# Moving query jobs, output products, weight pieces and scan-stage work to other slots in a decoder layer on one core

## What was changed

In the last group the fourth query job goes from slot 4 to slot 10 and the sum of its squares from slot 5 to slot 11; heads 0 and 1 of tile 0's output product go into slots 13 and 15; the first expert's weight pieces go from slots 5 to 8 into slots 12 and 13, and the last output weights' pieces from slots 11 to 15 into slots 9 and 10. At the end of the attention the remaining products, the transposes of x and half of o_low are in another order, and the first two bias additions of the experts stand ahead of the router. Ahead of the first scores two query heads are computed instead of three; the third goes into slot 2. In the scan GpSimd computes rk ahead of the step's first product and the low part of the keys one product earlier, and the key transposes are issued in another order.

```diff
+WO_LAST = (13, 15)
+A_LAST, B_LAST = (12, 12, 13, 13), (9, 10, 10, 10)
+Q_LAST, SS_LAST = {2: 2, 10: 3}, {3: 2, 11: 3}
 Q_NEXT, Q_THIS = {10: 0, 14: 1}, {2: 2, 4: 3}
 SS_NEXT, SS_THIS = {12: 0, 15: 1}, {3: 2, 5: 3}
 A_AT, B_AT = (5, 6, 7, 8), (11, 12, 14, 15)
+SS_FIRST = {1: 1, 3: 2, 5: 3}
...
             turn_k(0, 0)
             turn_k(0, 1)
-            for c in range(NCH):
-                next_b(c)
+            next_b(0)
+            turn_k(1, 1)
+            next_b(1)
             turn_k(1, 0)
+            next_b(2)
+            next_b(3)
             next_c(0)
-            turn_k(1, 1)
...
             for j in range(2, CT - 1):
+                turn_k(j, 1)
                 turn_k(j, 0)
-                turn_k(j, 1)
...
             for j in range(1, STEPS):
-                if j > 1:
-                    k_low(j - 2)
                 if j < STEPS - 1:
                     u_of(j + 1)
-                ahead(j + 1, 0)
                 if j > 1:
                     rk_of(j - 1)
-                ahead(j + 1, 1)
+                ahead(j + 1, 0, 1)
                 pair_add(j)
...
-                ahead(j + 1, 2, 3)
-            k_low(CT - 2)
+                ahead(j + 1, 2)
+                k_low(j - 1)
+                ahead(j + 1, 3)
...
             def slot(g, s, ph, first=False, final=False):          # GpSimd
-                if s in SS_THIS:
-                    cq_of((g, SS_THIS[s]))
+                this = SS_FIRST if first else SS_LAST if final else SS_THIS
+                if s in this:
+                    cq_of((g, this[s]))
...
-                for c, at in enumerate(A_FIRST if first else A_AT):
+                for c, at in enumerate(A_FIRST if first else A_LAST if final else A_AT):
                     if s == at:
                         w_piece(0, g + 1, c, (S["q_mm"], 4 * g + 4) if c == 0 else None)
-                if s in B_AT:
-                    w_piece(1, g, B_AT.index(s), (S["wo_mm"], 4 * g) if s == B_AT[0] and not first else None)
+                for c, at in enumerate(B_LAST if final else B_AT):
+                    if s == at:
+                        w_piece(1, g, c, (S["wo_mm"], 4 * g) if c == 0 and not first else None)
...
             stats(2)                                               # VectorE
+            o_low_half(1)
             apply_norm(2)
-            o_low_half(1)
             xT_low(2)
...
+            dve.wait_ge(S["ld_be"], 16)
+            bias(0, 0, 0, first=True)
+            bias(0, 0, 1, first=True)
             dve.wait_ge(S["const_ready"], 4 + NE)
...
+                job = Q_LAST if final else Q_THIS                  # TensorE
+                if s in job:
+                    if first and s == 2:
+                        pe.wait_ge(S["v_lo"], 2 * (CT + TT))
+                    pe.wait_ge(S["q_lo"], 4 * g + job[s])
+                    if final and job[s] == 3:
+                        pe.wait_ge(S["wo_add"], 4 * g)
+                    q_job(g, job[s])
...
+                if final and s in WO_LAST:
+                    if s == WO_LAST[0]:
+                        pe.wait_ge(S["q_lo"], 4 * g + 4)
+                    wo_job(g, 0, heads=(WO_LAST.index(s),))
...
             ss_job(0, 0, q0b[0])
-            pe.wait_ge(S["v_lo"], 2 * (CT + TT))
-            q_job(0, 2, q0b[2])
-            pe.wait_ge(S["q_lo"], 2)
-            ss_job(0, 1, q0b[1])
...
             pe.wait_ge(S["exp_done"], END - 1)
-            for t in (0, 1):
-                wo_job(KVH - 1, t, fbank[t], (0, 1))
+            wo_job(KVH - 1, 1, fbank[1], (0, 1))
             values(KVH, 2)
             values(KVH, 3)
+            for t in (0, 1):
+                wo_job(KVH - 1, t, (PG, fbank[1])[t], (2,))
+            for t in (0, 1):
+                wo_job(KVH - 1, t, (PG, fbank[1])[t], (3,))
+            values(KVH, 4)
+            values(KVH, 5)
             pe.wait_ge(S["exp_done"], END)
             for t in (2, 3):
-                wo_job(KVH - 1, t, fbank[t], (0, 1))
-            for h in (2, 3):
-                for t in (0, 1):
-                    wo_job(KVH - 1, t, fbank[t], (h,))
-            values(KVH, 4)
-            values(KVH, 5)
-            for t in (2, 3):
-                wo_job(KVH - 1, t, fbank[t], (2,))
+                wo_job(KVH - 1, t, fbank[t], (0, 1, 2))
+            xT_transpose(2)
             pe.wait_ge(S["o_lo"], 4 * KVH + 1)
             for t in (2, 3):
                 wo_job(KVH - 1, t, fbank[t], (3,))
-            xT_transpose(2)
```

More of the change, by code:

```diff
@@ L202, in decoder_layer @@
         xtb = [kvp[0:2], ptb, ptb, [PO[:, :], PG[:, :]]]
-        q0b = [PTT[:, 0:512], PTT[:, 512:1024], PO[:, :]]
+        q0b = [PTT[:, 0:512], PTT[:, 512:1024]]
         fbank = [PS[0][:, 0:512], PS[0][:, 512:1024], PS[1][:, 0:512], PS[1][:, 512:1024]]
@@ L498, in cq_of @@
                 pool.tensor_tensor(cq[:, h, :], ssq[:, h, :], half[:, 0:TT], ALU.pow).then_inc(S["cq_done"], 1)
-            for h in range(2):
-                cq_of((0, h))
+            cq_of((0, 0))
             def slot(g, s, ph, first=False, final=False):
-                if s in SS_THIS:
-                    cq_of((g, SS_THIS[s]))
+                this = SS_FIRST if first else SS_LAST if final else SS_THIS
+                if s in this:
+                    cq_of((g, this[s]))
                 if s in SS_NEXT and not final:
                     cq_of((g + 1, SS_NEXT[s]))
-                for c, at in enumerate(A_FIRST if first else A_AT):
+                for c, at in enumerate(A_FIRST if first else A_LAST if final else A_AT):
                     if s == at:
                         w_piece(0, g + 1, c, (S["q_mm"], 4 * g + 4) if c == 0 else None)
-                if s in B_AT:
-                    w_piece(1, g, B_AT.index(s), (S["wo_mm"], 4 * g) if s == B_AT[0] and not first else None)
+                for c, at in enumerate(B_LAST if final else B_AT):
+                    if s == at:
+                        w_piece(1, g, c, (S["wo_mm"], 4 * g) if c == 0 and not first else None)
             for s in range(SLOTS):
@@ L745, in slot @@
                 act.wait_ge(S["negb_done"], n + 1)
-                if s in SS_THIS:
-                    act.wait_ge(S["ss_read"], 4 * g + SS_THIS[s] + 1)
+                this = SS_FIRST if first else SS_LAST if final else SS_THIS
+                if s in this:
+                    act.wait_ge(S["ss_read"], 4 * g + this[s] + 1)
                 if s in SS_NEXT and not final:
@@ L756, in slot @@
                     p_high(g, s, first)
-                if s + 1 in Q_THIS and not (first and s + 1 == 2):
-                    q_evac(g, Q_THIS[s + 1])
+                job = Q_LAST if final else Q_THIS
+                if s + 1 in job:
+                    q_evac(g, job[s + 1])
                 if s + 1 in Q_NEXT and not final:
@@ L762, in _ @@
             act.wait_ge(S["kv_mm"], 4 * (CT + TT))
-            for h in range(GRP - 1):
+            for h in range(2):
                 q_evac(0, h, q0b[h], first=True)
@@ L1014, in slot @@
                     recip(n, s)
-                if s in SS_THIS:
-                    ss_evac(g, SS_THIS[s], ring(ph + s)[3])
+                this = SS_FIRST if first else SS_LAST if final else SS_THIS
+                if s in this:
+                    ss_evac(g, this[s], ring(ph + s)[3])
                 if s in SS_NEXT and not final:
@@ L1030, in slot @@
                     wo_add(g - 1, WO_AT.index(s + 1))
-                if s + 1 in Q_THIS and not (first and s + 1 == 2):
-                    q_low(g, Q_THIS[s + 1])
+                job = Q_LAST if final else Q_THIS
+                if s + 1 in job:
+                    q_low(g, job[s + 1])
                 if s + 1 in Q_NEXT and not final:
@@ L1036, in _ @@
             dve.wait_ge(S["kv_mm"], 4 * (CT + TT))
-            for h in range(GRP - 1):
+            for h in range(2):
                 q_low(0, h, q0b[h])
-                if h:
-                    ss_evac(0, h - 1, q0b[h - 1])
+            ss_evac(0, 0, q0b[0])
             for s in range(SLOTS):
@@ L1059, in _ @@
             o_low_half(0)
-            wo_add(KVH - 1, 0, fbank[0])
+            wo_add(KVH - 1, 0)
             wo_add(KVH - 1, 1, fbank[1])
@@ L1072, in _, with bias @@
             xT_low(3)
+            def bias(ep, u, t, first=False):
+                J = 8 * ep + 4 * u + t
+                dve.wait_ge(S["f_mm"], J + 1)
+                if not (first and u == 0 and t < 2):
+                    dve.wait_ge(S["relu_done"], J - 1)
+                dve.tensor_tensor(zb[t % 2], fbank[t], be_s[:, 2 * ep + u, :], ALU.add).then_inc(S["z_done"], 1)
+            dve.wait_ge(S["ld_be"], 16)
+            bias(0, 0, 0, first=True)
+            bias(0, 0, 1, first=True)
             dve.wait_ge(S["const_ready"], 4 + NE)
@@ L1094, in _ @@
             dve.tensor_tensor(wsel[:, :, :], wsel[:, :, :], wtmp[:, :, :], ALU.add).then_inc(S["lg_w"], 1)
[L1095 to L1102, removed]
             def gather(J, t):
@@ L1109, in _ @@
```

(26 more changed lines are left out.)

## The computation

```python
def layer(x, ctx):
    x = layernorm(x + scan(x))          # h = exp(dt*A)*h + dt*B*x ; y = sum(C*h) + D*x ; 16 states, 512 channels
    # 32 query heads, 8 key/value heads of 128; keys and values over concat(ctx, x): 768 rows per batch
    q, k = rms_norm(x @ Wq, qn), rms_norm(kv @ Wk, kn)
    p = softmax(q @ k.T / sqrt(128))
    x = layernorm(x + (p @ (kv @ Wv)) @ Wo)
    y_all = relu(einsum('bsd,edh->bseh', x, W_e) + b_e)
    return layernorm(x + take(y_all, top_k(x @ W_gate + b_gate, 2)).mean(axis=2))
```

## Baseline

| | before |
|---|---|
| median of 3 runs | 803.12 us (802.12 to 803.8) |
| the profiled execution's own time | 802.14 us |
| its span in the profile | 800.3 us |
| TensorE (PE) busy | 742.8 us, 93% |
| VectorE (DVE) busy | 585.7 us, 73% |
| ScalarE (ACT) busy | 480.5 us, 60% |
| GpSimd (POOL) busy | 384.0 us, 48% |
| mean granted TensorE clock | 0.975 |

### Profiler output for the unedited kernel

One profiled execution on the slowest core, in us unless ns is written; L12 is line 12 of the kernel. 1 busy time (PEld: TensorE's weight loads), 2 busy tenths in 40 slices (PEclk: granted clock), 3 DMA queues, 4 the chain that ended last, 5 costly groups with the idle time before them and its releaser, 6 DMA issues.

```text
span 800.3 us, 14897 instructions
## 1 busy us (share of the span) xinstructions
PE 742.8 (93%) x5576; PEld 464.3 (58%) x5576; DVE 585.7 (73%) x969; ACT 480.5 (60%) x1082; POOL 384.0 (48%) x346
## 2 busy tenths in 40 slices
PE   5489899999998999999999999999999998889995
PEld 2155555665446666676765766766666666544442
DVE  4989799984246886776876876876877868367665
ACT  4876788765456775675775774765766757223221
POOL 2799989934205325315315324432452354057781
PEclk8699899999999999999999999999999999999998
DMA  7802621225346988697686886984985887712211
GB/s 227 363 1 53 159 79 27 28 53 132 54 111 159 145 180 159 121 177 144 139 159 126 158 170 115 177 163 92 193 162 102 171 170 143 160 53 72 93 45 52
DMA packets 246452, 101.85 MB, mean 127 GB/s; under 512 B 230048, under 2 KB 230112, under 8 KB 245488
## 3 DMA queue, kind: packets, MB, share of 16 engines
q1 hardware_dynamic: 244432, 100.76, 58.4%
q10 hardware_dynamic: 1952, 0.19, 0.2%
HBM read 43.18 MB, written 1.11 MB: 55 GB/s over the span
## 4 chain that ended last, share of the span: by engine, by line
PE 40%; DVE 20%; ACT 7%; issue 3%; DMA 1%; POOL 0%; POOLq 0%; DVEq 0%; ACTq 0%
PE SR L1462 9%; PE POG L1314 9%; DVE mx L1012 7%; PE POG L1355 6%; PE POG L1291 5%; DVE RA L992 4%; PE SR L1329 4%; DVE RB L992 2%; DVE negb L1023 2%; PE SR L1334 2%; PE SR L1300 2%; ACT RB L753 2%; ACT RA L725 2%; DVE RA L981 2%; ACT RA L722 1%
## 5 line engine op out<-in xcount | busy, mean ns | idle before, releaser
L753 ACT ACTIVATE RB<-SR,negb,cq 128x768 f32<-128x768 f32 x128 | 126.7, 990 | 132.4 <-DVE negb L1023 130.5
L498 POOL TENSOR_TENSOR cq<-ssq,half 128x4 f32<-128x4 f32 x32 | 33.2, 1038 | 228.9 <-DVE ssq L986 228.9
L435 POOL TENSOR_TENSOR RB<-RB 128x512 f16<-128x512 f32 x96 | 136.7, 1424 | 8.0
L1012 DVE TENSOR_REDUCE mx<-SR 128x1 f32<-128x768 f32 x128 | 121.4, 948 | 0.0
L1355 PE MATMUL POG<-RA,RB 128*128 128x128 f16 x768 | 106.0, 220 | 0.0
L1329 PE MATMUL SR<-kTc,RA 128*128 128x512 f16 x384 | 104.4, 381 | 0.9 <-ACT RB L753 0.9
L1355 PE MATMUL POG<-RA,Vc_hi 128*128 128x128 f16 x1024 | 92.9, 220 | 7.0 <-DMA RA<-RB 3.0
L433 POOL TENSOR_SCALAR RB<-RB 128x512 f16<-128x512 f32 x96 | 65.2, 679 | 53.5 <-PE POG L1314 39.4
L1355 PEld LDWEIGHTS POG<-RA,Vc_hi 128*128 128x128 f16 x1024 | 72.7, 98 | 24.9 <-issue 7.4
L1462 PE MATMUL SR<-RB 128*128 128x512 f16 x384 | 83.5, 379 | 2.8 <-DVE RB L927 1.7
L1291 PE MATMUL POG<-RB 128*128 128x512 f16 x360 | 82.6, 379 | 0.0
(11 more groups left out here) (147 smaller groups left out, 1311.9 us busy)
## 6 DMA issues: line engine op xcount, KB each, us to landing
RB<-wa SPq DMA_DIRECT2D x48, 256.0 KB, 3.8
RB<-wb SPq DMA_DIRECT2D x48, 256.0 KB, 3.7
RB<-scratch SPq DMA_DIRECT2D x16, 512.0 KB, 5.7
kTc<-pieces SPq DMA_DIRECT2D x4, 1024.0 KB, 8.8
RA<-be SPq DMA_DIRECT2D x1, 2048.0 KB, 7.6
RB<-xT SPq DMA_DIRECT2D x4, 256.0 KB, 3.9
Vc_hi<-pieces SPq DMA_DIRECT2D x1, 1024.0 KB, 18.0
RB<-pieces SPq DMA_DIRECT2D x1, 1024.0 KB, 19.9
```

The costliest lines, as they stand in the source:

```text
L435: last = pool.tensor_tensor(w[1][:, c, :], f[:, c, :], w[0][:, c, :], ALU.subtract)
L753: act.activation(Pb[s % RING], ring(ph + s)[0], ACT.Exp, scale=cq[:, h, t:t + 1], bias=negb[:, s:s + 1], accum_out=lsum[:, s:s + 1]).then_ ...
L1012: dve.reduce_max(mx[:, s:s + 1], ring(ph + s)[0], AX.X).then_inc(S["mx_done"], 1)
```

## Expected

TensorE is 93% busy over the span, but something else sets the pace where the change acts. 803.1 - 3 - 2 - 0 - 1 gives about 797, forecast as 798 us for DMA traffic; range 792 to 803.5.

## On the chip

Change in run time: -0.44%.

| | before | after |
|---|---|---|
| median of 7 runs | 802.84 us (801.11 to 804.1) | 799.18 us (798.5 to 800.29) |
| the profiled execution's own time | 802.14 us | 800.11 us |
| its span in the profile | 800.3 us | 798.3 us |

The ratio is 0.9956, with a 95% interval of 0.9941 to 0.9970: 0.44% faster, 3.7 us.

What follows compares the result with a forecast made beforehand.

Steps and rivals of the forecast that it cites:

- Scan: Scan stage, 80 to 100 us: rk ahead of the state product starts k_full and the projections earlier; 3 us won.
- Entry: Attention's entry, 240 to 260 us: two heads ahead of scores start first exp about 3 us sooner; 2 us won.
- Last group: Last group, 660 to 700 us: moves' gain given back by delayed transposes; 0 counted, 5 us faster or 3 slower possible.
- The stall: Last group: SyncE waits in slot 9 for expert pieces; six transposes queued behind land near 695 instead of 688.7 us.
- The 5.95 us of idle time: Last group and behind it: moving work from a full TensorE to idle slots could win most of 5.95 us.
- Tail: Behind the last group: bias additions ahead of the router and the earlier half of o_low win about 1 us.
- DMA traffic: Whole kernel: an earlier start partly meets DMA traffic, so 798 us was forecast instead of about 797.

## Looking back

### Why the sum was close and three of its steps were not

The kernel became 3.7 us faster, 799.18 us against 802.84, where 798 was forecast. The main cause is the scan stage. With the scan's part alone the kernel took 799.46 us against 802.90, 3.4 us less: rk, the keys' scale, came ahead of a product on GpSimd, together with another order of the key transposes. The rest of the change nearly cancels, because a new stall in the last group eats what entry, tail and the moves themselves win.

**Scan, forecast at 3 us because rk comes earlier.** The size held; the reason was half of it. With rk alone moved the kernel took 805.68 us, 2.8 us more than before: ScalarE then waited 9.0 us, where it had waited 0.2, for key buffers that the transposes of the tile before had not yet read. With rk left in place and the rest of the scan's part done, nothing measurable changed (801.83 against 802.46 us). With rk and the order of the transposes it took 798.61 us, the whole gain of the part. The prediction never asked what held the buffer that the earlier result is written into. The earlier key remainder was not needed.

**Entry, forecast at 2 us by computing two query heads instead of three ahead of the first scores.** The first exponential did come sooner, 9.00 instead of 12.25 us behind the first query job. But the query job in slot 10, some 34 us behind, came only 0.5 us sooner (34.02 against 34.52). Before, TensorE waited 0.91 us for the first exponential, 1.14 for the squares of a head and 1.86 for a transpose. After, the wait for the exponential was gone, but there were two waits for squares (0.62 and 1.30 us), and 1.42 for a transpose; the granted clock between 240 and 260 us was 0.91 in both. This part had no run of its own, but the other traces bear the 0.5 us out: with the old entry it was 34.49 to 34.54 us and with the new one 34.01, and in one trace of each that had a granted clock of 0.91 between 260 and 280 us it was 35.46 and 34.86.

**Last group, forecast at 0, the step that failed most.** The forecast set a stall, with six transposes landing near 695 instead of 688.7 us, against most of 5.95 us of TensorE's idle time to be won. The stall came as foreseen: the weight pieces, put behind the fourth query job, ended at 675.11 us; SyncE stood from 667.95 to 675.14 us in front of its weight load; and TensorE stood still for 4.53 us for a transpose queued behind that load. The times foreseen, 681 us for the pieces' end and 695 for the last transposes, were on the time line of the kernel before. The changed kernel entered the last group 4.68 us earlier; put on that time line, its pieces ended at 679.8 us, and its last transposes, issued by 689.73, were issued by 694.4, so these steps held.

What failed in the last group is the gain. With the old slots put back the kernel took 795.72 us, so the moves as made cost 3.5 us. With only the loads issued behind the transposes it took 794.32 us, 4.9 us less than the changed kernel. So the stall costs 4.9 us, and the moves freed of it end 1.4 us under the old slots, which is within the uncertainty of the two runs. The 5.95 us of idle time was never there to win in full: with the stall gone TensorE still waited 3.9 us between 640 and 720 us for VectorE to empty the output bank, and it had waited 2.8 us for that with the old slots. The traces agree: from the first row maximum of the last group to the first expert matmul it took 73.00 us before, 76.51 after the change, 72.70 with the old slots and 70.92 with the loads behind the transposes.

In these traces the clock adds to the stall, which the forecast of this step left out. Behind the 4.53 us TensorE's granted clock fell to 0.56 and 0.59 in two stretches of 4 us, and four matmuls of a value product took 0.63 us there, against 0.39 before the stall. With the loads moved the clock fell too, behind a wait of 2.5 us, but only to 0.66 and 0.91. How the 4.9 us divide between wait and clock was not measured.

**Tail, forecast at 1 us for two bias additions ahead of the router and an earlier half of o_low, the low part of the attention's output.** From the first expert matmul to the end it took 97.63 us, 0.83 less than before. In the other traces it was 98.45 to 98.54 us with the old tail and 97.66 with the new one; two with a granted clock of 0.91 between 700 and 720 us took 100.00 (old) and 99.20 (new).

That the total came out near is in part luck. Entry and last group together fell 5.0 us short of the forecast. Against that the scan stage gave more than 3 us: in the four other traces that have rk early and the new order of the transposes it took 139.07 to 139.60 us from first to last scan, 4.4 to 5.0 less than the 144.03 before; the 141.00 us of the changed kernel's own trace are the exception. And 1 us had been taken off the sum because an earlier start would meet DMA traffic, a term that no run shows.

The run with the old slots shows the same. It gained 7.2 us on the kernel before, more than 3.4 us for the scan's part, 0.5 for entry and 0.8 for tail. Its profiled execution was 6.5 us shorter than that of the kernel before, and of this 4.4 us lie between first and last scan, 0.5 in the entry and 0.8 in the tail. The intervals of the runs, about 2 us either way, leave room for the rest.

### What to carry to other kernels

A queue that issues both loads and transposes is an engine like any other: when work is moved later, look through the other engines' programs for what waits on its semaphore, and at what stands behind that wait. A result that comes earlier helps only as far as the buffer it is written into is free, so ask for the second-longest wait before counting the first as won. When a change has several parts, a sum that fits can hide a part that loses: here 4.9 us lay behind one wait.

### What the runs showed of the hardware that was not expected

TensorE's clock made the same work differ between executions. In the changed kernel, and in the one that only moves the last loads, the same 24 matmuls of the scan stage follow idle times of 2.91 and 2.96 us. The changed kernel:

```profile
80.55 8.29 PE L1169 MATMUL POG<-RA 128*128 128x512 f16 x24 [2.91 <-ACT RA L614]
```

with the last loads moved:

```profile
80.93 5.35 PE L1170 MATMUL POG<-RA 128*128 128x512 f16 x24 [2.96 <-ACT RA L615]
```

The first ran partly at the lower of the clock's two levels (1.2 and 2.4 GHz; the granted clock of 80 to 100 us was 0.84), the second at the higher (1.00). In two more kernels with the same scan stage they took 6.88 us behind 2.95 us of idle time and 7.04 us behind 3.12. The difference of 2.94 us is as large as the gain of the scan stage in the changed kernel's trace. Up to those matmuls the two traces above agree to 0.1 us, counted from the first scan; the next quarter of the scan starts 2.9 us later in the changed kernel, and 1.5 us of that remain at the last scan (141.00 against 139.50 us). The Trainium skill, "TensorE: Matmul & The Clock Gate", section "What's actually happening", says that the count of slow matmuls of one kernel varies from run to run; these two rows, from kernels that are the same up to that place, agree.
